# A third bank for the scores of the second attention, with stacks and maxima sharing the other three

### What does this kernel compute?

```python
def _L0_ffn_ref(x, ln1_w, ln2_w, wqkv, wo, gate_w, w13, w2):
    ...                                   # rmsnorm, qkv: 16 query heads of 16, 4 key heads
    q = _apply_rope(q, cos, sin)
    k = _apply_rope(k, cos, sin)
    k = jnp.repeat(k, groups, axis=2)     # groups = 4
    v = jnp.repeat(v, groups, axis=2)
    scores = jnp.einsum('bqhd,bkhd->bhqk', q, k) * HD ** (-0.5)
    scores = jnp.where(causal[None, None], scores, jnp.finfo(scores.dtype).min)
    probs = jax.nn.softmax(scores, axis=-1)
    attn = jnp.einsum('bhqk,bkhd->bqhd', probs, v).reshape(B, S, NH * HD)
    x = x + jnp.einsum('bso,ho->bsh', attn, wo)
    ...                                   # rmsnorm, router, top 2 of 8 experts
```

### Which lines change?

The scores get three banks. The stacks lose their own bank: each stack and each maximum takes one of three shared banks, from a table computed at build time by who is modelled to be free first (a stack holds its bank for 5 uses of the table, a maximum for 2). One semaphore for each shared bank replaces the counters of copied stacks and used maxima. The stacks come at slots 0, 3, 8, 12, 16 instead of 0, 2, 7, 11, 15, the maxima one slot later, the turns of the negated maxima at slots 26 and 9 instead of 23 and 6.

```diff
-STACK_SLOTS = (0, 2, 7, 11, 15)
-MAX_START = 5
+STACK_SLOTS = (0, 3, 8, 12, 16)
+MAX_START = 6
...
-TURN_SLOTS = (MAX_START + 18, MAX_START + NU2 + 1 - NU2)
-SCORE_BANKS, MAX_BANKS = 2, 3
+TURN_SLOTS = (MAX_START + 20, MAX_START + 3)
+SCORE_BANKS, MAX_BANKS = 3, 3
...
+SHARED = [x for k in range(NU2) for x in [("stack", n) for n, at in enumerate(STACK_SLOTS) if at == k]
+          + [("max", u) for u in MAX_AT.get(k, ())] + [("late", u) for u in MAX_AT.get(k + NU2, ())]]
+def share_banks():
+    free, last, bank = [0] * MAX_BANKS, [-1] * MAX_BANKS, {}
+    for m, x in enumerate(SHARED):
+        b = min(range(MAX_BANKS), key=lambda i: (max(free[i], m), last[i]))
+        bank[x], last[b] = b, m
+        free[b] = m + (STACK_HOLD if x[0] == "stack" else MAX_HOLD)
+    return bank
+STACK_HOLD, MAX_HOLD = 5, 2
...
-        TR = ps("b_TR", [P, BANK])[0:STACK, :].bitcast(BF16)
+        TR = [m[0:STACK, :].bitcast(BF16) for m in MX]
...
+        bank_used = [sem(f"b_bank_used{i}") for i in range(MAX_BANKS)]
...
                 for c in range(2):
                     if u == HALF_MAX[c] - 1:
-                        dve.wait_ge(s["max_used"], n * NU2 + u + 1 + MAX_BANKS)
+                        for b in range(MAX_BANKS):
+                            y = [y for y in SHARED[:SHARED.index(x) + 1] if SHARED_BANK[y] == b and y[0] == x[0]][-1]
+                            dve.wait_ge(bank_used[b], used_so_far(n1, n2, y) + 1)
...
-            def stack(n1, p, n):
+            def stack(n1, n2, p, n):
+                bank_free(n1, n2, ("stack", n))
...
-                if (i, ch) == MAXU[0]:
-                    stacked(n, h + 2)
-                pe.wait_ge(s["max_used"], n * NU2 + u + 1)
-                last = pe.matmul(MX[u % MAX_BANKS][:, 0:w], ...
+                if x[0] == "max" and (i, ch) == MAXU[0]:
+                    for y in (("stack", 0), ("stack", h + 1)):
+                        pe.wait_ge(bank_used[SHARED_BANK[y]], used_so_far(n1, n2, y) + 1)
+                bank_free(n1, n2, x)
+                last = pe.matmul(MX[SHARED_BANK[x]][:, 0:w], ...
```

More of the change, by code:

```diff
@@ L1053, with used_so_far @@
 TRAIL = 2
-STACK_SLOTS = (0, 2, 7, 11, 15)
-MAX_START = 5
+STACK_SLOTS = (0, 3, 8, 12, 16)
+MAX_START = 6
 TAKE2 = (24, 8)
 HALF_MAX = (16, NU2)
-TURN_SLOTS = (MAX_START + 18, MAX_START + NU2 + 1 - NU2)
-SCORE_BANKS, MAX_BANKS = 2, 3
+TURN_SLOTS = (MAX_START + 20, MAX_START + 3)
+SCORE_BANKS, MAX_BANKS = 3, 3
 OUT_SLOTS = (16 + LAG2 + 5, LAG2 + 3)
 MAX_AT = {k: [n for n in range(NU2) if n + MAX_START == k] for k in range(MAX_START + NU2)}
+SHARED = [x for k in range(NU2) for x in [("stack", n) for n, at in enumerate(STACK_SLOTS) if at == k]
[8 more added lines that the diff above has]
+STACK_HOLD, MAX_HOLD = 5, 2
+SHARED_BANK = share_banks()
+SHARED_USES = [sum(SHARED_BANK[x] == b for x in SHARED) for b in range(MAX_BANKS)]
+LATE_USES = [sum(SHARED_BANK[x] == b and x[0] == "late" for x in SHARED) for b in range(MAX_BANKS)]
+def used_so_far(n1, n2, x):
+    bank = SHARED_BANK[x]
+    mine = [y[0] for y in SHARED[:SHARED.index(x)] if SHARED_BANK[y] == bank]
+    if n2 is None:
+        return LATE_USES[bank] + len(mine) - mine.count("late")
+    if n1 is None:
+        return (n2 + 1) * SHARED_USES[bank] + mine.count("late")
+    return n1 * SHARED_USES[bank] + len(mine)
 def attention_two(nc, stack_dram, V2, A2):
@@ L1091, in attention_two @@
         SM = ps("b_SM", [P, BANK])
-        TR = ps("b_TR", [P, BANK])[0:STACK, :].bitcast(BF16)
-        names = ("consts", "dve_consts", "stack_ready", "stack_copied", "max_ready", "max_used", "minus_ready",
+        TR = [m[0:STACK, :].bitcast(BF16) for m in MX]
+        names = ("consts", "dve_consts", "stack_ready", "max_ready", "minus_ready",
                  "turn_ready", "turn_copied", "scores_ready", "exp_done", "masked", "pv_done",
@@ L1175, in _ @@
             act.sem_inc(s["exp_done"], SCORE_BANKS)
-            act.sem_inc(s["stack_copied"], 1)
             act.sem_inc(s["OT_copied"], 2)
@@ L1196, in step @@
                         n = STACK_SLOTS.index(k)
+                        bank = SHARED_BANK["stack", n]
                         act.wait_ge(s["stack_ready"], n1 * (GROUP + 1) + n + 1)
                         if n == 0:
-                            act.activation(K[p][0:STACK, :], TR, ACT.Copy).then_inc(s["stack_copied"], 1)
+                            act.activation(K[p][0:STACK, :], TR[bank], ACT.Copy).then_inc(bank_used[bank], 1)
                         else:
-                            act.activation(Q[p][0:STACK, :, n - 1, :], TR.rearrange("p (c s) -> p c s", c=2),
-                                           ACT.Copy).then_inc(s["stack_copied"], 1)
+                            act.activation(Q[p][0:STACK, :, n - 1, :], TR[bank].rearrange("p (c s) -> p c s", c=2),
+                                           ACT.Copy).then_inc(bank_used[bank], 1)
                     if n3 is not None and k == TAKE2[1]:
@@ L1214, in _ @@
             dve.wait_ge(s["consts"], 6)
-            dve.sem_inc(s["max_used"], MAX_BANKS)
+            for b in range(MAX_BANKS):
+                dve.sem_inc(bank_used[b], LATE_USES[b])
             dve.sem_inc(s["turn_copied"], 1)
@@ L1229, in rows_out, with reduce_max @@
                     inv[:, c, :, :].rearrange("p t (h a) -> p t h a", a=1).to_broadcast([P, 4, GROUP, DH2]), ALU.mult).then_inc(s["A2_done"], 1)
-            def reduce_max(n, u):
+            def reduce_max(n, u, n1, n2, x):
                 h, i, ch = MAX2[u]
                 w = min(BANK, (i + 1) * P - ch * BANK)
+                bank = SHARED_BANK[x]
                 dve.wait_ge(s["max_ready"], n * NU2 + u + 1)
@@ L1237, in reduce_max @@
                     dve.sem_inc(s["due"], 1)
-                    dve.tensor_tensor_reduce(MX[u % MAX_BANKS][:, 0:w], MX[u % MAX_BANKS][:, 0:w], causal[:, BANK - w:], 1.0, 3 * NEG,
-                                             ALU.add, ALU.max, peak[:, h, i, ch:ch + 1]).then_inc(s["max_used"], 1)
+                    dve.tensor_tensor_reduce(MX[bank][:, 0:w], MX[bank][:, 0:w], causal[:, BANK - w:], 1.0, 3 * NEG,
+                                             ALU.add, ALU.max, peak[:, h, i, ch:ch + 1]).then_inc(bank_used[bank], 1)
                 else:
-                    dve.tensor_reduce(peak[:, h, i, ch:ch + 1], MX[u % MAX_BANKS][:, 0:w], AX.X, ALU.max).then_inc(s["max_used"], 1)
+                    dve.tensor_reduce(peak[:, h, i, ch:ch + 1], MX[bank][:, 0:w], AX.X, ALU.max).then_inc(bank_used[bank], 1)
                 for c in range(2):
                     if u == HALF_MAX[c] - 1:
-                        dve.wait_ge(s["max_used"], n * NU2 + u + 1 + MAX_BANKS)
+                        for b in range(MAX_BANKS):
+                            y = [y for y in SHARED[:SHARED.index(x) + 1] if SHARED_BANK[y] == b and y[0] == x[0]][-1]
+                            dve.wait_ge(bank_used[b], used_so_far(n1, n2, y) + 1)
                         dve.tensor_reduce(minus[c][:, :, :], peak[:, :, 4 * c:4 * c + 4, :], AX.X, ALU.max,
@@ L1263, in step @@
                         if n1 is not None:
-                            reduce_max(n1, u)
+                            reduce_max(n1, u, n1, n2, ("max", u))
                     for u in MAX_AT.get(k + NU2, ()):
                         if n2 is not None:
-                            reduce_max(n2, u)
+                            reduce_max(n2, u, n1, n2, ("late", u))
                     for c, m in ((0, n1), (1, n2)):
@@ L1310, in turn_out, with bank_free @@
                 last.then_inc(s["OT_ready"], 1)
-            def stacked(n, count):
-                pe.wait_ge(s["stack_copied"], n * (GROUP + 1) + count + 1)
+            def bank_free(n1, n2, x):
+                v = used_so_far(n1, n2, x)
+                if not isinstance(v, int) or v > 0:
+                    pe.wait_ge(bank_used[SHARED_BANK[x]], v)
             def turned(n, c):
@@ L1319, in rows_done, with maximum @@
                 pe.wait_ge(s["A2_done"], n * 2 + c + 2)
-            def stack(n1, p, n):
+            def stack(n1, n2, p, n):
+                bank_free(n1, n2, ("stack", n))
                 for t in range(ST_N):
-                    last = pe.transpose(TR[:, t * P:(t + 1) * P], stk[p][:, t, (n - 1) % (GROUP + 1), :], identb[:, :])
+                    last = pe.transpose(TR[SHARED_BANK["stack", n]][:, t * P:(t + 1) * P], stk[p][:, t, (n - 1) % (GROUP + 1), :], identb[:, :])
                 last.then_inc(s["stack_ready"], 1)
-            def maximum(n, p, u):
+            def maximum(n, p, u, n1, n2, x):
                 h, i, ch = MAX2[u]
                 w = min(BANK, (i + 1) * P - ch * BANK)
-                if (i, ch) == MAXU[0]:
-                    stacked(n, h + 2)
-                pe.wait_ge(s["max_used"], n * NU2 + u + 1)
-                last = pe.matmul(MX[u % MAX_BANKS][:, 0:w], Q[p][0:STACK, i // 4, h, i % 4 * P:(i % 4 + 1) * P],
+                if x[0] == "max" and (i, ch) == MAXU[0]:
```

(11 more changed lines are left out.)

### What did one profiled run look like?

The page is one execution under the profiler, slowest core; times in us unless marked ns, Lnnn a source line. Parts: engine busy times, 40 slices in busy tenths (PEclk is TensorE's granted clock), DMA queues, the critical chain, the costliest instruction groups (busy, mean ns, idle before and its releaser), DMA issues. The chain is left out here.

```text
span 2882.9 us, 55995 instructions
## 1 busy us (share of the span) xinstructions
PE 2472.5 (86%) x12338; PEld 1394.0 (48%) x12339; DVE 1636.9 (57%) x4355; ACT 1480.1 (51%) x3189; POOL 910.2 (32%) x1663
## 2 busy tenths in 40 slices
PE   4999999999999999999735888888888739999980
PEld 2555565555655556555522333333332625666650
DVE  5666654666466664666287777777774362222227
ACT  2656644566355663565256477666666422222222
POOL 0244433444344442445313122222222023333320
PEclk8999999999999999999868699999998859999995
DMA  2011100001001110101124111110010531111114
GB/s 98 16 27 26 41 23 18 23 26 36 19 19 26 26 42 14 28 24 30 41 92 176 32 33 32 33 33 26 24 32 16 172 128 40 45 45 45 46 42 169
DMA packets 132932, 134.67 MB, mean 47 GB/s; under 512 B 65792, under 2 KB 102400, under 8 KB 131072
## 3 DMA queue, kind: packets, MB, share of 16 engines
q1 hardware_dynamic: 123712, 109.57, 12.6%
q0 software_dynamic: 6912, 18.88, 2.0%
q10 hardware_dynamic: 2112, 4.19, 0.4%
HBM read 87.50 MB, written 33.82 MB: 42 GB/s over the span
## 5 line engine op out<-in xcount | busy, mean ns | idle before, releaser
L1191 ACT ACTIVATE b_P<-b_SC 128x512 f32<-128x512 f32 (+3 forms) x768 | 347.0, 491 | 200.8 <-PE b_SC L1289 187.0
L296 POOL TENSOR_TENSOR a_A<-a_A,a_P 128x512 f32<-128x512 f32 (+3 forms) x320 | 320.3, 1001 | 304.9 <-PE a_O L600 292.0
L448 ACT ACTIVATE a_P<-a_SC 128x512 f32<-128x512 f32 (+3 forms) x640 | 293.7, 469 | 229.7 <-PE a_SC L583 194.3
L506 DVE CUSTOM_DVE_ANT_0 a_MX<-a_MX,a_causal 128x128 f32<-128x128 f32 (+3 forms) x512 | 249.9, 500 | 203.1 <-PE a_MX L649 191.5
L1238 DVE CUSTOM_DVE_ANT_0 b_MX<-b_MX,b_causal 128x128 f32<-128x128 f32 (+3 forms) x512 | 251.0, 500 | 146.5 <-PE b_MX L1333 126.8
L582 PE MATMUL a_SC<-a_QR,a_KR 128*128 128x512 f32 (+3 forms) x768 | 320.0, 420 | 6.9 <-DMA a_QS<-a_minusT 2.9
L1132 POOL TENSOR_SCALAR_AFFINE_SELECT b_P<-b_P 128x128 f32<-128x128 f32 x512 | 147.1, 292 | 506.5 <-ACT b_P L1191 498.3
L649 PE MATMUL a_MX<-a_KR,a_QR 128*128 128x512 f32 (+3 forms) x768 | 289.9, 386 | 14.1 <-DVE a_peak L506 10.6
L1289 PE MATMUL b_SC<-b_Q,b_K 98*128 98x512 bf16 (+3 forms) x768 | 254.2, 341 | 44.7 <-ACT b_P L1191 35.2
L1333 PE MATMUL b_MX<-b_K,b_Q 96*128 96x512 bf16 (+3 forms) x768 | 254.1, 342 | 16.5 <-ACT b_Q L1201 10.6
L583 PE MATMUL a_SC<-a_QS,a_KS 65*128 65x512 f32 (+3 forms) x768 | 265.8, 350 | 0.0
(11 more groups left out here) (258 smaller groups left out, 4057.0 us busy)
## 6 DMA issues: line engine op xcount, KB each, us to landing
a_inv<-inv_rows SPq DMA_DIRECT2D x128, 128.0 KB, 2.9
stack_rows<-p_stk SPq DMA_DIRECT2D x32, 480.0 KB, 2.6
a_W<-in_w_pair SPq DMA_DIRECT2D x34, 384.0 KB, 3.4
b_stk<-stack_rows SPq DMA_DIRECT2D x136, 96.0 KB, 2.0
W<-in_w SPq DMA_DIRECT2D x8, 1024.0 KB, 5.3
n_x<-in_x SPq DMA_DIRECT2D x4, 1024.0 KB, 9.7
a_xT<-hold SPq DMA_DIRECT2D x4, 1024.0 KB, 4.7
p_x<-in_x SPq DMA_DIRECT2D x4, 1024.0 KB, 9.7
```

What stands on the lines that cost most here:

```text
L296: eng.tensor_tensor(acc[h][c][:, a:], acc[h][c][:, a:], buffer(n, h)[:, a:], ALU.add).then_inc(added[h], 1)
L448: act.activation(buffer(n, h)[:, a:], SC[h][:, a:], ACT.Exp, scale=DH1 ** -0.5).then_inc(s["exp_done"], 1)
L506: dve.tensor_tensor_reduce(MX[c % MAX_BANKS1][:, 0:w], MX[c % MAX_BANKS1][:, 0:w], causal[:, BANK - w:], 1.0, 3 * NEG, ALU.add, ALU.max, p ...
L1191: act.activation(probs[k % RING2][:, a:], SC[k % SCORE_BANKS][:, a:], ACT.Exp, scale=DH2 ** -0.5).then_inc(s["exp_done"], 1)
```

### How fast was the old version?

| what | value |
|---|---|
| median of three runs | 2881.28 us (2872.05 to 2885.27) |
| profiled execution, its time | 2884.62 us |
| its span | 2882.9 us |
| first and last score of the second attention | 1614.1 and 2233.0 us |
| last exponential starts | 2233.3 us |
| TensorE clock granted, 1650 to 2200 us | 0.97 to 1.00 of full |
| busy, 1800 to 1850 us | TensorE 43.94, VectorE 36.10, ScalarE 33.44 us of 50 |
| copy of a stack on ScalarE (96x1024) | 1.01 to 1.04 us |
| exponentials of the phase, L1191 | 347.0 us busy, 491 ns each |

### What was predicted before the run?

It took the TensorE-ScalarE handshake over two score banks as the bound. Of a possible 4.6 us a step (73 us), half was counted on, some 2.2 us a step or 35 us, giving 2846 us, between 2815 and 2880.

### Faster or slower?

Faster: a run takes 1.5% less time than it did.

The changed kernel takes 2830.86 us (median of four runs, 2829.44 to 2831.93) against 2877.2 us before (four runs, 2872.05 to 2885.27). The ratio is 0.9846, with a 95% interval of 0.9828 to 0.9864: 46 us faster.

The account below looks back on a forecast made before the run.

Parts of the forecast that it names:

- What limits the phase: Second attention: TensorE and ScalarE hand over two score banks; in 300 us weight loads wait 100.9 us, ScalarE 79.7 us.
- The size in a steady step: All 0.38 us gone in twelve groups would save 4.6 us a step; half counted, some 2.2 us left.
- a group of four slots: Between probabilities-times-V blocks at 1830.71 and 1833.91: 3.20 us, of which TensorE's own work 2.82 us and waiting 0.38 us.
- the other half: Part of the 4.6 us a step not counted on, beside stack copies and late negated maxima; 2.2 us stays.
- the copies of the stacks: On ScalarE; maxima of heads 1 to 3 begin two slots later, so TensorE waits more than 0.6 us a step.
- the late half of the negated maxima: Turns at slot 9 instead of 6, must land before slot 16; about 3 us of slack before.
- way to the other side: Stack holds a bank, maxima wait 1 us at each of four heads; about 2908 us; chance of slower 0.09.
- The number of steps: Second attention's scores: sixteen steps of 38.7 us, 619 us; some 2.2 us saved a step, 35 us in all.
- The later slots: Late negated maxima turn at slot 9 instead of 6 and must land before slot 16, about 3 us slack before.

### Why was the prediction right in its direction and short by a quarter?

The prediction was 2846 us, from 2815 to 2880; the kernel took 2830.86 us.

**What limits the phase.** It said that the two score banks tie TensorE and ScalarE together, and that a third loosens them. That is the main cause. With the score banks alone put back to two in the changed kernel, it took 2895.65 us, 1.0048 of the kernel before; with three it is at 0.9846. The third score bank is worth two per cent, more than the whole gain, since the table and the later slots by themselves bring nothing: the later slots alone took 2888.18 us, 1.0031 of before. In 300 us of the phase TensorE's weight loads of scores waited 100.9 us for exponentials before and 43.7 us after.

**The size in a steady step.** It took 0.38 us of waiting in a group of four slots, twelve groups, and counted on half: 2.2 us a step. Measured were 2.26 us (38.64 to 36.38), of which 0.14 us is a fall of TensorE's clock in one step of the profiled execution of before. That the sum came out is in part luck. The waiting in that group was taken too small: the sum gave TensorE eight matmuls of 512 columns, but one of them has 128, and the group closed by 0.51 us, from 3.20 to 2.69, and not by half of 0.38. Nor is one group like the twelve. The seven groups behind the last stack gained 1.9 us a step, the five with stacks 0.3, and two of these, the fourth and fifth, took 0.6 us more each.

**Where the other half goes.** This step missed. It gave the other half to the copies of the stacks, which TensorE meets two slots later, and to the late half of the negated maxima, which turns at slot 9 instead of 6. The copies hold TensorE's maxima for 8.6 us in 300 us, where it was 4.8: with steps of 36.4 and 38.6 us that is 1.0 against 0.6 us a step. For the late rows TensorE waited once in the whole phase, 0.7 us. The large new wait is another: TensorE's maxima wait for VectorE to free a shared bank, 62.7 us in 300 us against 11.3 before. The prediction had named VectorE only in its way to the other side. That this wait costs time is shown by sparing VectorE 6.4 us a step: with the plain maximum reductions reading 128 instead of 512 columns the step fell from 36.38 to 34.82 us and the kernel to 2807.87 us, 0.9753 of before.

**The number of steps and the last one.** It multiplied 2.2 us by sixteen. Fifteen periods at 2.26 us are 34 us; the first gained 1.8 us beyond that, in a stretch (1600 to 1650 us) in which TensorE's clock was granted at 0.71 before and 0.86 after. The last step, behind its first slots with neither stacks nor maxima beside the scores, gained far more: 12.9 us in the profiled executions, from 37.6 to 24.7 us. Two things are in it. At full clock a last step with two score banks took 28.9 and 29.1 us, so 4.3 us are the bank's own. The other 8.6 us, an estimate, are TensorE's clock, granted at 0.50 in most of that step before the change. TensorE was waiting between scores ahead of the fall, busy 3.88 us of 5; but the kernel that was busy 7.61 and 7.80 us of 10 in its last step kept the full clock, so the cause of the fall stays open. With three score banks and the old slots the clock fell too, for 3.4 us of a last step of 27.4 us.

The clock differs by execution: in one set of 17 runs of the kernel before, the four with a mean granted clock of 0.942 took 2873.16 to 2878.11 us, the four at 0.937 took 2881.05 to 2886.66 us; the changed kernel stayed at 0.943 to 0.944 and within 2.5 us. Against the middle of the four at 0.942, 2874.85 us, the changed kernel is 44 us faster; so the clock, wherever in the kernel it fell, gives some 2 to 6 us of the gain, an estimate that depends on which median of before one starts from (2877.2 or 2881.05 us). The Trainium skill, page "TensorE: Matmul & The Clock Gate", Part 1, has the clock at one of two levels by how busy the engine was lately, and lets the same kernel differ from run to run. The trace agrees on the two levels, 0.50 and 1.00, and the runs of before lie up to 16.5 us apart, the fastest at a mean clock of 0.942 and the slowest at 0.934; how the busy time sets the level, the traces here do not settle, as said above. A run that filled the last step with idle matmuls held the clock at 1.00 and won nothing (2883.06 us, 1.0012 of before): its last step took 33.0 us, 4.0 us more than the 29.0 us at full clock without the filler, about half of the 8.6 us of the fall. That its median is still no lower than that of the kernel before says that the fall weighs less over many executions than in the profiled one.

Of the 44 us, some 38 are in the phase: 48.6 us less the 8.6 of the last step and the 2.0 by which the one steady step with a fall was longer. The rest lies outside the phase. In the profiled executions 4.5 us lie ahead of the changed code. The first load of the second attention starts at 1578.8 us before and at 1574.3 after, and at 1578.7 to 1587.7 us in the six experiments, though the program ahead of it is the same in all eight. So these 4.5 us belong to the profiled executions, and no run shows that the change brings them.

**The way to the other side.** It feared that with a bank held by a stack the maxima wait 1 us at each of four heads, which outweighs the 2.3 us gained. With two score banks a cost of the sharing is not shown (1.0048 against 1.0031, intervals that overlap). The danger lay nearby: with the third score bank taken from the maxima for good, and the stacks in their own bank at the old slots, the kernel took 2934.55 us, 1.0183 of before, because the maxima then waited 97.9 us in 300 us for VectorE. The Trainium skill, page "PSUM — Partial Sum Buffer", section "PSUM bank collisions raise a hardware error", asks for guards by bank and not by address; the changed kernel guards each shared bank by one semaphore, and no run here shows what happens without it. The table lends a maximum bank to a stack and gives it back for the slots in which VectorE needs three.

**The later slots.** The prediction priced them only as a loss. With the old slots the third bank brought 0.99 of before instead of 0.9846; the later ones are worth 16 us with it by these ratios, and cost some 7 us without it (2888.18 against 2881.05 us), part of which is clock. In the run with the old slots one more stack a step waited 0.9 us for VectorE's bank; that this is the reason was not isolated.

### What carries over to other kernels?

When a bank is to be added for two engines that wait on each other, ask whose bank it was: with the stacks sharing, the third score bank and its slots gave -1.5% (-1.0% with the old slots), and taken from the maxima for good it gave +1.8%. Time-share the bank that is idle for most of a step, and try its users a slot apart, since places that cost time before can pay with the new bank. When one wait is taken away, look for the engine that releases the next one, and count a last step without overlapped work by itself.

### What did the runs show of the hardware?

At the 1.2 GHz level TensorE's records showed 9.21 us busy of 10 with 36 matmuls (2220 to 2230 us before the change), at the 2.4 GHz level 9.01 us with 60 (2170 to 2180 us after it). The busy share of the records does not tell the two levels apart; the count of matmuls does. Nor did a lower busy share go with a fall each time: 3.88 us of 5 came just ahead of one, and 7.61 us of 10 passed in another kernel at full clock. A reduction of 128 columns on VectorE took 289 ns and one of 512 columns 688 ns.
